# Input stage as a pipeline over batches, with the convolution by channel halves and its first strip on TensorE

### Which function is being tuned?

```python
shortcut = input.transpose(0, 2, 3, 1)
xn = _ln(shortcut, ln1_w, ln1_b)
xz = jnp.einsum('bhwc,ec->bhwe', xn, in_proj_w)
xw, z = jnp.split(xz, 2, axis=-1)
xc = xw.transpose(0, 3, 1, 2)
xc = lax.conv_general_dilated(xc, conv_w, (1, 1), 'SAME', feature_group_count=DI, ...)
xc = _silu(xc + conv_b[None, :, None, None])
s0 = _local_scan(xc, WSZ, False)
s1 = _local_scan(xc, WSZ, True)
xs = jnp.stack([s0, s1, s0[..., ::-1], s1[..., ::-1]], axis=1)
...            # selective scan over 4096 steps, norm, gate by _silu(z), projection,
...            # channel attention block, linear attention and a quantised feed-forward
```

### Which lines change?

The stage becomes a pipeline over batches. The next batch's norm and projection run while the current batch is still convolved, and the first and last batches have bodies of their own outside the loop. The convolution on VectorE goes by channel halves in strips of 16 rows, with the taps of two strips interleaved five steps apart; the normalisations and reversed copies are placed at fixed steps between them. The first strip (16 rows) of each half is computed on TensorE, as nine matmuls with diagonal matrices for each tile of eight rows, accumulated in PSUM, from where the SiLU reads. The projection has two PSUM banks in place of four. All eight tiles of the input have a buffer. The order of stores, and the waits that go with all this, change too.

```diff
@@ phase_inputs: buffers
+        eye, diag = sb("p1_eye", [C, C]), sb("p1_diag", [C, 2, 9, C])
         eps = sb("p1_eps", [C, 1])
-        X = sb("p1_x", [C, 4, PT])
+        X = sb("p1_x", [C, NT, PT])
...
-        po = psum("p1_po", [C, 4, PT])
+        po = psum("p1_po", [C, 2, PT])
+        pz = psum("p1_pz", [C, 2, PT])
...
+        STRIPS, TAPS, LAG = 4, 9, 5
+        ROWS = H // STRIPS
+        TILES = 2 * (STRIPS - 1)
+        STEPS = TILES // 2 * TAPS + LAG
+        OPS = TILES * TAPS
+
+        def strip(q):
+
+            return ROWS if q == 1 else ROWS * q - 1, H if q == STRIPS - 1 else ROWS * q + ROWS - 1
+
+        def strip_of(t):
+
+            return min((WS * t + WS) // ROWS, STRIPS - 1)
+
+        def convolved(m, tap):
+
+
+            s = m // 2 * TAPS + tap
+            if m % 2 == 0:
+                return s + 1 + max(s - LAG, 0)
+            return min(s + LAG, TILES // 2 * TAPS - 1) + 1 + s + 1
+
         block = ctx.enter_context(nc.Block())
+
+        def batch_loop(eng, body):
+
+            body(0, True, True)
+            with eng.Fori(1, B - 1) as b:
+                body(b, False, True)
+            body(B - 1, False, False)
...
@@ sync engine
+            def load_x(b):
                 for t in range(NT):
-                    sp.wait_ge(S.centered, done(b * NT + t + 1 - 4))
-                    sp.dma_start(X[:, t % 4, :], a.x[b, :, t * PT:(t + 1) * PT]).then_inc(x_loaded[t % 4], 16)
+                    sp.wait_ge(S.centered, done((b - 1) * NT + t + 1))
+                    sp.sem_inc(S.passed, 1)
+                    sp.dma_start(X[:, t, :], a.x[b, :, t * PT:(t + 1) * PT]).then_inc(x_loaded[t], 16)
+
+            def store_u(b, h):
+                for k in (0, 1, 2, 3):
+                    sp.wait_ge(u_made[k], done((b * 2 + h + 1) * (NT if k < 2 else 1)))
+                    sp.sem_inc(S.passed, 1)
+                    sp.dma_start(a.u[b, k, :, :, h, :].rearrange("c p t -> p c t"),
+                                 U[:, k, :].rearrange("p (c t) -> p c t", c=NC)).then_inc(u_stored[k], 16)
+
+            def body(b, first, more):
+                if more:
+                    load_x(b + 1)
+                if not first:
+                    store_u(b - 1, 1)
                 sp.wait_ge(S.z_silu, done(b + 1))
+                sp.sem_inc(S.passed, 1)
                 sp.dma_start(a.zs[b], Z[:, :, :]).then_inc(S.z_stored, 16)
-                for h in range(2):
-                    for k in (0, 2, 1, 3):
-                        sp.wait_ge(u_made[k], done((b * 2 + h + 1) * (NT if k < 2 else 1)))
-                        sp.dma_start(a.u[b, k, :, :, h, :].rearrange("c p t -> p c t"),
-                                     U[:, k, :].rearrange("p (c t) -> p c t", c=NC)).then_inc(u_stored[k], 16)
+                store_u(b, 0)
+
+            load_x(0)
+            batch_loop(sp, body)
+            store_u(B - 1, 1)
...
@@ tensor engine
+            def project(b, t):
+                n = b * NT + t
+                pe.wait_ge(S.normed, done(n + 1))
+                for j in range(4):
+                    pe.wait_ge(S.evacuated, done(n * 4 + j - 1))
+                    nc.tensor.matmul(po[:, j % 2, :], w_in_ln[:, j * C:(j + 1) * C], XN[:, t % 2, :],
+                                     start=True, stop=True).then_inc(S.projected, 1)
+
+            def convolve(b, h):
+                pe.wait_ge(S.evacuated, done((b * NT + 2) * 4 + h + 1))
+                for k in range(2):
+                    pe.wait_ge(u_made[k], done((b * 2 + h - 1) * NT + 2))
+                for tap in range(TAPS):
+                    for t in range(2):
+                        top = t * WS + tap // 3
+                        op = nc.tensor.matmul(pz[:, t, :], diag[:, h, tap, :],
+                                              P[:, h, top:top + WS, tap % 3:tap % 3 + W],
+                                              start=(tap == 0), stop=(tap == TAPS - 1))
+                        if tap == TAPS - 1:
+                            op.then_inc(S.conv_pe, 1)
+
+            def norm(b, with_convolution):
+                centre(b, 0)
                 for t in range(NT):
                     if t + 1 < NT:
-                        centre(t + 1)
-                    variance(t)
+                        centre(b, t + 1)
+                    if t == 0 and with_convolution:
+                        convolve(b - 1, 1)
+                    variance(b, t)
                     if t > 0:
-                        project(t - 1)
-                project(NT - 1)
+                        project(b, t - 1)
+                project(b, NT - 1)
+
+            def body(b, first, more):
+                convolve(b, 0)
+                if more:
+                    norm(b + 1, True)
+                else:
+                    convolve(b, 1)
+
+            norm(0, False)
+            batch_loop(pe, body)
...
@@ scalar engine
+            def evacuate(b, t):
+                n = b * NT + t
+                for j in range(4):
+                    if j == 1:
+                        q = strip_of(t) if t > 0 else 0
+                        if q == 0:
+                            act.wait_ge(S.conv_pe, done(b * 4))
+                        else:
+                            act.wait_ge(S.convolved, done((b - 1) * OPS + convolved(2 + q, TAPS - 1)))
+                    act.wait_ge(S.projected, done(n * 4 + j + 1))
...
+            def norm(b):
                 nc.scalar.preload_act_table_set("natural_log_exp_and_others")
...
+                act.wait_ge(S.z_stored, done(b * 16))
+                square(b, 0)
                 for t in range(NT):
                     if t + 1 < NT:
-                        square(t + 1)
-                    rstd(t)
-                    if t == 1:
-                        act.wait_ge(S.convolved, done(b * NT * 18))
-                        act.wait_ge(S.z_stored, done(b * 16))
+                        square(b, t + 1)
+                    rstd(b, t)
                     if t > 0:
-                        evacuate(t - 1)
-                evacuate(NT - 1)
+                        evacuate(b, t - 1)
+                evacuate(b, NT - 1)
...
+            def silu_u(b, h, k, t):
+                if t == 0:
+                    act.wait_ge(u_stored[k], done((b * 2 + h) * 16))
+                    act.wait_ge(u_made[k + 2], done(b * 2 + h))
+                if t < 2:
+                    act.wait_ge(S.conv_pe, done((b * 2 + h) * 2 + t + 1))
+                    rows = pz[:, t, :].rearrange("p (i w) -> p i w", i=WS)
+                else:
+                    act.wait_ge(S.convolved, done(b * OPS + convolved(3 * h + strip_of(t) - 1, TAPS - 1)))
+                    rows = A[:, h, t * WS:(t + 1) * WS, :]
...
+            def silu_half(b, h):
+                for k in range(2):
+                    for t in range(2):
+                        silu_u(b, h, k, t)
+                for k in range(2):
+                    for t in range(2, NT):
+                        silu_u(b, h, k, t)
+
+            def body(b, first, more):
+                silu_half(b, 0)
+                if more:
+                    norm(b + 1)
+                silu_half(b, 1)
+                if more:
+                    silu_z(b + 1)
+
+            norm(0)
+            silu_z(0)
+            batch_loop(act, body)
...
@@ vector engine
+            for h in range(2):
+                for tap in range(TAPS):
+                    nc.vector.tensor_scalar(diag[:, h, tap, :], eye[:, :], conv_w[:, h, tap:tap + 1], None,
+                                            ALU.mult).then_inc(S.w1_scaled, 1)
...
+            def convolve(b, m, tap):
+                h, q = m // 3, m % 3 + 1
+                top, end = strip(q)
+                src = P[:, h, top + tap // 3:end + tap // 3, tap % 3:tap % 3 + W]
+                if tap == 0:
+                    dve.wait_ge(S.evacuated, done((b * NT + 2 * q + 1) * 4 + h + 1))
                     for k in range(2):
-                        dve.wait_ge(u_made[k], done((b * 2 + h + 1) * NT))
-                        dve.wait_ge(u_stored[k + 2], done((b * 2 + h) * 16))
-                        nc.vector.tensor_copy(U[:, k + 2, :], U[:, k, ::-1]).then_inc(u_made[k + 2], 1)
+                        dve.wait_ge(u_made[k], done((b * 2 + h - 2) * NT + 2 * q + 2))
+                    op = nc.vector.tensor_scalar(A[:, h, top:end], src, conv_w[:, h, 0:1], None, ALU.mult)
+                else:
+                    dve.wait_ge(S.convolved, done(b * OPS + convolved(m, tap - 1)))
+                    op = nc.vector.scalar_tensor_tensor(A[:, h, top:end], src, conv_w[:, h, tap:tap + 1],
+                                                        A[:, h, top:end], ALU.mult, ALU.add)
+                op.then_inc(S.convolved, 1)
+
+            def reverse(b, h, k):
+                dve.wait_ge(u_made[k], done((b * 2 + h + 1) * NT))
+                dve.wait_ge(u_stored[k + 2], done((b * 2 + h) * 16))
```

(137 more changed lines are left out.)

### Where does the old version spend its time?

One profiled execution on the slowest core, in us unless ns is written; L12 is line 12 of the kernel. 1 busy time (PEld: TensorE's weight loads), 2 busy tenths in 40 slices (PEclk: granted clock), 3 DMA queues, 4 the chain that ended last, 5 costly groups with the idle time before them and its releaser, 6 DMA issues. The chain is left out here.

```text
span 13611.5 us, 117723 instructions
## 1 busy us (share of the span) xinstructions
PE 8791.2 (65%) x25048; PEld 2468.4 (18%) x25048; DVE 11321.1 (83%) x7704; ACT 7116.5 (52%) x9476; POOL 9943.9 (73%) x4196
## 2 busy tenths in 40 slices
PE   3333666666666666666666666666666663777777
PEld 1111111111111111111111111111111110222223
DVE  6666899999999999999999999999999996334333
ACT  4444555555555555555555555555555552444444
POOL 0000899999999999999999999999999996221220
PEclk6666777777777777777777777777777776888888
DMA  3333877877778778777877778788778785232330
GB/s 97 108 104 104 182 170 176 180 176 179 178 173 180 177 174 180 175 171 178 180 176 179 175 176 179 175 178 179 172 174 179 176 181 126 71 78 61 83 78 24
DMA packets 581968, 2062.08 MB, mean 151 GB/s; under 512 B 82550, under 2 KB 87542, under 8 KB 566774
## 3 DMA queue, kind: packets, MB, share of 16 engines
q1 hardware_dynamic: 581366, 2056.97, 66.0%
HBM read 1599.50 MB, written 457.18 MB: 151 GB/s over the span
## 5 line engine op out<-in xcount | busy, mean ns | idle before, releaser
L698 POOL TENSOR_TENSOR dBu<-rep,BC 128x1024 f32<-128x1024 f32 x3072 | 7157.2, 2355 | 1455.8 <-DMA rep<-dd_dram 1405.8
L494 PE MATMUL py<-hC,fold 128*32 128x512 f32 x12288 | 2957.3, 860 | 2582.2 <-POOL hC L705 2469.0
L543 ACT ACTIVATE pd<-rep,a_now 128x1024 f32<-128x1024 f32 x3072 | 3420.6, 1113 | 1226.5 <-DVE hC L666 996.9
L658 DVE TENSOR_TENSOR_SCAN pd<-pd,carry,dBu 128x1024 f32<-128x1024 f32 x1536 | 3596.0, 2341 | 0.0
L705 POOL TENSOR_TENSOR hC<-h,BC 128x1024 f32<-128x1024 f32 x1024 | 2401.5, 2345 | 457.5 <-DVE h L658 411.4
L666 DVE TENSOR_TENSOR hC<-pd,BC 128x1024 f32<-128x1024 f32 x2048 | 2508.1, 1225 | 181.1 <-DVE pd L658 44.5
L658 DVE TENSOR_TENSOR_SCAN h<-pd,carry,dBu 128x1024 f32<-128x1024 f32 x768 | 1797.9, 2341 | 0.0
L555 ACT ACTIVATE carry<-pd 128x1 f32<-128x1 f32 x1536 | 262.1, 171 | 2677.8 <-DVE hC L666 2612.9
L494 PEld LDWEIGHTS py<-hC,fold 128*32 128x32 f32 x12288 | 515.4, 137 | 4792.5 <-POOL hC L705 3203.9
L658 DVE TENSOR_TENSOR_SCAN pd<-pd,dBu 128x1024 f32<-128x1024 f32 x512 | 1168.0, 2281 | 50.3 <-issue 44.8
L1264 POOL TENSOR_TENSOR p_yn<-p_yn,p_z 96x1024 f32<-96x1024 f32 x64 | 149.8, 2346 | 1192.0 <-DMA p_z<-zs_dram 775.4
(11 more groups left out here) (142 smaller groups left out, 9176.8 us busy)
## 6 DMA issues: line engine op xcount, KB each, us to landing
rep<-dd_dram SPq DMA_DIRECT2D x1024, 768.0 KB, 12.2
BC<-bc_dram SPq DMA_DIRECT2D x2048, 256.0 KB, 9.2
u_dram<-p_u SPq DMA_DIRECT2D x64, 1536.0 KB, 15.2
u<-u_dram SPq DMA_DIRECT2D x128, 768.0 KB, 5.5
dd_dram<-LG SPq DMA_DIRECT2D x256, 384.0 KB, 4.4
dd_dram<-RL SPq DMA_DIRECT2D x256, 384.0 KB, 3.0
y_dram<-y SPq DMA_DIRECT2D x256, 384.0 KB, 11.2
p_y<-y_dram SPq DMA_DIRECT2D x64, 1536.0 KB, 13.9
```

The source lines that it names most:

```text
L494: last = mm(py[32 * g:32 * g + 32, t2(t)], fold[:, :], hC[:, j % 2 * 3 + g, t2(t)], start=(j % 4 == 0), stop=(j % 4 == 3), skip_group_chec ...
L543: go(pd[:, i % 2, :], rep[:, half, 0, g, :], ACT.Exp, scale=a_now[:, i:i + 1]).then_inc(S.exped, 1)
L658: v.tensor_tensor_scan(dst, pd[:, i % 2, :], dBu[:, i % 4, :], carry[:, i:i + 1] if c else 0.0, ALU.mult, ALU.add).then_inc(S.scanned, 1)
L698: nc.gpsimd.tensor_tensor(dBu[:, i % 4, :], rep[:, half, 1, g, :], BC[:, s, 0, r, :], ALU.mult).then_inc(S.dbu, 1)
```

### How fast was the old version?

| | before |
|---|---|
| median time | 13606.55 us (13604.83 to 13621.68) |
| profiled execution, its own time | 13613.26 us |
| its span | 13611.5 us |
| PE busy | 8791.2 us (65%) |
| DVE busy | 11321.1 us (83%) |
| ACT busy | 7116.5 us (52%) |
| POOL busy | 9943.9 us (73%) |
| start of the last reversed copy (L267), near the end of the input stage | 1324.6 us |

### What did the forecast say?

The prediction took waits between engines to bound the input stage before, and TensorE after, at 110 us a batch: 7 x (165 - 110) = 385 us plus about 30 us, about 400 us gone, so 13,200 us, between 13,110 and 13,310.

### What happened to the run time?

Run time went down by 3.1%.

The changed kernel takes 13185.53 us (median; 13177.6 to 13193.39) against 13608.40 us before: ratio 0.9685, 95% interval 0.9674 to 0.9697. The forecast was 13,200 us. The total hides two numbers that partly cancel: the input stage became 483 us shorter, and the scan, whose code did not change, 58 us longer.

What follows compares the result with a forecast made beforehand.

Steps and rivals of the forecast that it cites:

- a chain of waits in which no engine was full: Input stage: eight batches one after another, 165 us each, engines busy 106 (VectorE), 73 (ScalarE), 62 us (TensorE); none bounds it.
- The forecast of VectorE's load: Input stage, per batch: six strips of nine taps about 67 us; with normalising and four reversals about 82 us.
- TensorE then sets the batch: Input stage: 42 us convolution bursts, 8 us SiLU waits, 60 us normalising and projecting make 110 us a batch.
- the rival that the forecast named: Input stage: cross waits of three engines serialise at the slow clock; 175 us a batch, kernel 13,690 us; slower: 0.02.
- the wait for z's store: Input stage: z store ahead of each batch's squares, named among the rival's cross waits, with no time of its own.
- fill and drain: Input stage: first batch's fill (about 60 us) and last's drain (about 75 us) cost about 30 us less than the batch replaced.
- only the input stage changes: Whole kernel: only the input stage changes; about 400 us go, all on the path, since the scan starts after it.

### Why the prediction of the total was right, and two of its steps were not

The forecast was 13,200 us (13,110 to 13,310) and the time 13185.53 us. It read the input stage as a chain of waits in which no engine was full, and forecast that a pipeline would take most of them out. That holds: a batch of the stage fell from 165.1 to 100.7 us, and the stage ends at 864.3 us in place of 1347.5. In the steady state VectorE, the busiest engine before, stood idle for 21.0 us of a batch in place of 58.6, and was busy for 78.2 us in place of 106.4; so 38 us of the 66 us were waits and 28 us work. TensorE took over 20.4 us of that work (with its strip given back, VectorE was busy for 98.6 us). The forecast of VectorE's load was 82 us (its 54 taps of 1.27 us are 68.6 us and not 67; a tap of 1,024 elements measured 1.27 us).

**The main cause, in parts.** Waits of the engines for each other and for a late load were taken out, and TensorE took work off VectorE. Four steps lead from the kernel before to the changed one, each measured as the difference of two kernels, in this one order:

- Input tiles asked for one batch ahead, alone on the kernel before: 165.1 to 145.8 us, 19.3 us. SyncE had asked for them behind the stores of the scan orders, and ScalarE then stood still for 21.6 us a batch. The forecast saw the idle time there but not the load that ended it.
- The rest of the rewrite without overlap of batches and without TensorE's strip (convolution by halves, strips of 16 rows, SiLUs of one half under the taps of the other): 145.8 to 131.6 us, 14.2 us. This is the difference of two kernels that differ in several things, which were not told apart.
- The strip on TensorE: 131.6 to 114.2 us, 17.4 us without the overlap; 12.8 us with it.
- The overlap of batches: 114.2 to 100.7 us, 13.5 us with TensorE's strip; 18.1 us without it (131.6 to 113.5).

Together 64.4 us a batch, and 450 us in the seven distances before rounding. So no single one is the cause: the four are of a size, 13.5 to 19.3 us. The strip on TensorE and the overlap of batches are each worth some 5 us less beside the other; the early load was measured on the kernel before alone, so its 19.3 us hold for that place in the order.

**Step that failed: "TensorE then sets the batch", 110 us.** The forecast added up TensorE's path: 42 us of convolution bursts, 8 us of waits for SiLUs and 60 us of norm. Measured: 99.2 us in the steady state, in which TensorE was busy for 80.5 us. Within the norm the picture was right, since TensorE was idle for only 0.3 us of an ordinary tile's 5.7; but a tile had been priced at 7.5 us. Outside the norm TensorE waited for ScalarE, 7.1, 4.6 and 1.5 us in three places, and there the batch hung on ScalarE (36.3 us of SiLUs, 10.7 us of waiting for the store of z) and on the fixed places of VectorE's instructions. With only ScalarE's wait for that store moved, and TensorE's work unchanged, the batch fell from 100.7 to 96.3 us; a batch that TensorE alone set would have stayed. The bursts were mis-sized too: a matmul instruction was priced at 0.6 us, between 0.49 us in a busy stretch and 0.65 us over a batch at a granted clock of 0.63. In the changed kernel the two bursts took 16.9 and 15.7 us; in the second the 36 instructions took 0.44 us each, at a granted clock of 1.00, that is the upper level, 2.4 GHz, and over a batch the clock was 0.90. The Trainium skill, page "TensorE: Matmul & The Clock Gate", section "Part 1: The HAM clock gate", says that the clock is held down by default and that activity of the array releases it; the trace agrees, with 80.5 us of matmuls in a batch of 99.2 at 0.90 against 62 in 165 at 0.63. So the rival that the forecast named, three engines waiting for each other at the slow clock, 175 us a batch, did not come about.

**Term left out: the wait for z's store.** ScalarE may not write the next batch's z before this batch's is stored. The forecast named this wait among the risks and gave it no time. It is 10.7 us of ScalarE's batch. With that wait moved from ahead of the squares to ahead of the first write of z the stage ended 29.7 us earlier, 4.4 us a batch; the rest of the 10.7 us was hidden, since VectorE comes to its first normalisation only about 4 us before it is served.

**Term that held: fill and drain.** Forecast 30 us less than the batch that they replace; measured 33 us (483 less 450). The forecast's own sum was 385 + 30 = 415 us, which it rounded to 400.

**Step that failed: only the input stage changes.** The scan's instructions are the same, yet each of 30 turns took 315.25 us in place of 313.33, 58 us. With idle instructions on four queues at the end of the input stage, so that the scan's loops began at the same places within 256 instructions as in the kernel before, the turn was 313.35 us and the kernel took 13129.44 us. So where the code lies costs the changed kernel 56 us at the median. A kernel whose input stage took 114.2 us a batch, with the scan placed as in the changed kernel, had the changed kernel's turn, 315.27 us, so it is not what the input stage does that counts. Which queue's restart matters, and why that place is dear, was not separated, and only one padding was run, so that the place within a block of 256 is what counts is argued. The Trainium skill, page "Runtime: NRT & Kernel Launch", section "Instruction fetch mechanics", says that the fetch is sequential, in blocks of 256 instructions, and that a taken branch whose target lies outside the two blocks at hand waits for a fetch; the turn's dependence on placement, 313.35 against 315.25 us, agrees with it, and no run here shows the fetch itself.

The two errors point opposite ways. A stage that gained 483 us and not 400 would have given about 13,125 us, and the scan took 58 us back; that 13,200 lay within 15 us of the time is luck. The range held without it.

### What carries over to other kernels?

Before a stage is rebuilt, look at what ends the longest idle time in it and when the awaited transfer was issued: here an input load behind stores was worth 19.3 us of a batch of 165.1, for eight buffers in place of four and a change of order. With engines that wait for each other by turns, a busy share names no bound; leave the suspect's work as it is, take a wait out elsewhere, and see whether the time follows. An edit that moves work from one engine to another does not answer this. When a stage ahead of a long hardware loop changes, compare the loop's turn before and after: 0.6% of a turn, times 30, took back an eighth of what the input stage had gained.

### What did the runs show of the hardware that was not expected?

The same loop took from 313.23 to 315.63 us a turn in eight kernels that differ only ahead of it. Between the kernel before and the changed one the difference arises once a turn, behind the jump back, where VectorE's wait for ScalarE rose from 96.5 to 174.0 us over 30 turns and fell to 97.7 us with the code placed as before. Two instructions more on ScalarE's queue, in the kernel with the later wait, went with 0.4 us more a turn, against 0.02 us between the two kernels whose scans lie at the same place.

The first tap of a strip, a tensor_scalar of f32, took 746 ns for 16 rows of 64, but 1204 ns for 15 rows and 1334 ns for 17, in the changed kernel's input stage:

```profile
L357 DVE TENSOR_SCALAR p_conv<-p_image,p_conv_w 96x1088 f32<-96x1088 f32 x16 | 21.4, 1334 | 0.0
L357 DVE TENSOR_SCALAR p_conv<-p_image,p_conv_w 96x960 f32<-96x960 f32 x16 | 19.3, 1204 | 36.4 <-ACT p_image L273 36.4
L357 DVE TENSOR_SCALAR p_conv<-p_image,p_conv_w 96x1024 f32<-96x1024 f32 x16 | 11.9, 746 | 25.9 <-ACT p_image L273 25.9
```

The other eight taps, which also read and add to what the strip holds, took 1207, 1274 and 1341 ns for 15, 16 and 17 rows. In the kernel before the first tap took 475 ns for 8 rows, and 670 and 802 ns for 7 and 9. So it is short where the number of rows is even, in both kernels; no run was made to test this.
